# Adding the high and low halves of an attention context block with an fp32 product against two stacked identities

### What does this kernel compute?

```python
scores = jnp.einsum('bqhd,bkhd->bhqk', query, key) * scale
probs = jax.nn.softmax(scores, axis=-1)
ctx = jnp.einsum('bhqk,bkhd->bqhd', probs, v).reshape(b, s, NH * DV)
return jnp.einsum('bsc,oc->bso', ctx, out_w)
```

### What was edited?

A constant `halves` of 128 by 64 is made once: the left and the right half of the identity, added. A product of a block of `o_sb` with it turns the block and adds its two halves. It replaces the transposes and VectorE's sum; VectorE then reads the sums directly from PSUM.

```diff
+        halves = sbuf(top, "halves", [P, LAT])
...
                 dve.wait_ge(pr.ones, 1)
+                nc.vector.tensor_tensor(halves[:, :], ident[:, 0:LAT], ident[:, LAT:P], ALU.add).then_inc(pr.halves, 1)
...
                     dve.wait_ge(at.oT, n + 1)
                     reach(dve, at.cT, n - 1)
-                    o_sum = ctx_tok[n % 2]
-                    nc.vector.reduce_sum(o_sum[:, :, :], C_BANK.rearrange("q (b e l) -> q b l e", b=HG, e=2), AX
-                                         ).then_inc(at.sum, 1)
-                    dve.wait_ge(at.sum, n + 1)
+                    o_sum = C_BANK[:, 0:HG * LAT].rearrange("q (b l) -> q b l", b=HG)
                     nc.vector.reciprocal(rec[:, :], o_sum[:, :, ONE]).then_inc(at.rec, 1)
                     dve.wait_ge(at.rec, n + 1)
-                    nc.vector.tensor_tensor(o_sum[:, :, :], o_sum[:, :, :],
+                    nc.vector.tensor_tensor(ctx_tok[n % 2][:, :, :], o_sum,
                                             rec[:, :].unsqueeze(2).to_broadcast([P, HG, LAT]), ALU.mult
                                             ).then_inc(at.ctx, 1)
...
                     pe.wait_ge(at.oev, n + 1)
+                    if n == 0:
+                        pe.wait_ge(pr.halves, 1)
                     reach(pe, at.shlo, min(n + 3, NG))
                     reach(pe, at.cT_lo, n)
                     for b in range(HG):
                         to = 2 * (b % 2) + b // 2
-                        ins = pe.transpose(C_BANK[:, to * P:(to + 1) * P], o_sb[n % 2][:, b, :], ident[:, :])
+                        ins = pe.matmul(C_BANK[:, to * LAT:(to + 1) * LAT], o_sb[n % 2][:, b, :], halves[:, :],
+                                        start=True, stop=True)
                     ins.then_inc(at.oT, 1)
```

More of the change, by code:

```diff
@@ L152, in __init__ @@
         self.consts = sem("cst_consts")
+        self.halves = sem("cst_halves")
         self.ones = sem("cst_ones")
@@ L266, in __init__ @@
         self.oT = sem("at_oT")
-        self.sum = sem("at_sum")
         self.rec = sem("at_rec")
```

### Where does the old version spend its time?

The page is one execution under the profiler, slowest core; times in us unless marked ns, Lnnn a source line. Parts: engine busy times, 40 slices in busy tenths (PEclk is TensorE's granted clock), DMA queues, the critical chain, the costliest instruction groups (busy, mean ns, idle before and its releaser), DMA issues.

```text
span 338.3 us, 5692 instructions; the slowest of 8 cores (336.3 to 338.3 us)
## 1 busy us (share of the span) xinstructions
PE 323.8 (96%) x1884; PEld 259.4 (77%) x1884; DVE 255.3 (75%) x422; ACT 229.3 (68%) x422; POOL 227.0 (67%) x207
## 2 busy tenths in 40 slices
PE   8999999998699999999999999999998989989996
PEld 7976989986377777787787787877876767768996
DVE  3487888788958797887887878878989957675632
ACT  2657433515468898878887888888878778846342
POOL 3564844756358998887887787888888578533413
PEclk9999999999789999999999999999999999999999
DMA  6999100000000000000000000000000000000010
GB/s 166 322 337 323 59 0 18 0 3 1 0 0 2 0 2 1 0 2 16 0 3 1 3 0 1 2 0 0 2 1 2 1 0 0 3 0 3 0 33 31
DMA packets 4748, 11.37 MB, mean 34 GB/s; under 512 B 624, under 2 KB 3568, under 8 KB 4080
## 3 DMA queue, kind: packets, MB, share of 16 engines
q1 hardware_dynamic: 4432, 10.88, 10.1%
q10 hardware_dynamic: 288, 0.14, 0.1%
HBM read 10.43 MB, written 0.52 MB: 32 GB/s over the span
## 4 chain that ended last, share of the span: by engine, by line
PE 75%; DVE 7%; POOL 6%; issue 6%; ACT 3%; DMA 1%; DVEq 0%; POOLq 0%; ACTq 0%
PE s_pair L1568 21%; PE pre_bank L1518 8%; PE pair L1585 7%; PE pair L1495 6%; PE pair L577 5%; PE pair L1597 4%; PE pre_bank L577 4%; POOL odd_lows L831 3%; PE bank L1631 3%; PE bank L593 3%; PE pre_bank L666 2%; PE s_pair L666 2%; PE bank L1608 2%; POOL even_lows L831 1%; DVE xn L447 1%
## 5 line engine op out<-in xcount | busy, mean ns | idle before, releaser
L1065 ACT ACTIVATE prob<-s_pair,raise_p 128x512 f32<-128x512 f32 x128 | 87.8, 687 | 34.6 <-PE s_pair L1568 30.6
L831 POOL TENSOR_TENSOR odd_lows<-prob,p_hi 128x512 f16<-128x512 f32 x53 | 72.9, 1390 | 24.7 <-ACT p_hi L1077 21.0
L831 POOL TENSOR_TENSOR even_lows<-prob,p_hi 128x512 f16<-128x512 f32 x53 | 72.9, 1387 | 23.2 <-ACT p_hi L1077 17.3
L1313 DVE TENSOR_REDUCE mx<-pre_bank 128x1 f32<-128x1024 f32 x58 | 70.8, 1221 | 19.0 <-PE pre_bank L1518 18.5
L1077 ACT ACTIVATE p_hi<-prob 128x512 fp32r<-128x512 f32 x120 | 75.4, 629 | 0.0
L1568 PE MATMUL s_pair<-q_hi,kst_lo 128*128 128x512 f32 x128 | 52.4, 409 | 1.0 <-DVE mx L1313 0.9
L1568 PE MATMUL s_pair<-q_hi,kst_hi 128*128 128x512 f32 x128 | 50.7, 396 | 0.0
L1568 PE MATMUL s_pair<-q_lo,kst_hi 128*128 128x512 f32 x128 | 50.5, 394 | 0.0
L1585 PE MATMUL pair<-p_hi,vst 128*128 128x512 f32 x128 | 40.1, 395 | 1.0 <-DVE p_hi L1347 1.0
L1518 PE MATMUL pre_bank<-kst_hi,q_hi 128*128 128x512 f32 x116 | 37.9, 408 | 3.0 <-DVE mx L1313 2.9
L1518 PEld LDWEIGHTS pre_bank<-kst_hi,q_hi 128*128 128x128 f32 x116 | 20.6, 190 | 13.6 <-issue 6.8
(11 more groups left out here) (239 smaller groups left out, 779.4 us busy)
## 6 DMA issues: line engine op xcount, KB each, us to landing
qn_raw<-in_qn SPq DMA_DIRECT2D x2, 1024.0 KB, 15.2
ow_raw<-in_ow SPq DMA_DIRECT2D x1, 2048.0 KB, 20.1
kvu<-in_kvu SPq DMA_DIRECT2D x1, 1024.0 KB, 10.8
qp_raw<-in_qp SPq DMA_DIRECT2D x1, 1024.0 KB, 20.8
dn_raw<-in_dn SPq DMA_DIRECT2D x1, 768.0 KB, 14.7
x<-in_x SPq DMA_DIRECT2D x2, 256.0 KB, 4.1
gu_raw<-in_gu SPq DMA_DIRECT2D x2, 256.0 KB, 5.9
gu_raw<-in_gu SPq DMA_DIRECT2D x1, 512.0 KB, 7.2
```

Of the source, the lines that this page charges most:

```text
L831: vec.tensor_tensor(p_lo[n % 2][:, kt, :], prob[:, kt % PROB_BUFS, :], f32(p_hi[:, kt % SPLIT_BUFS, :]), ALU.subtract).then_inc(done, 1)
L1065: nc.scalar.activation(prob[:, kt % PROB_BUFS, :], S_BANK[kt % 2], ACT.Exp, bias=raise_p[:, :], scale=SCALE).then_inc(at.e, 1)
L1313: nc.vector.reduce_max(mx[n % 2][:, b:b + 1], maxima_bank(n, b), AX).then_inc(at.mx, 1)
```

### What were the times without the change?

| what | value |
|---|---|
| median of 3 runs | 340.31 us |
| the profiled execution | 340.12 us, span 338.3 us (slowest core) |
| TensorE matmuls | 323.8 us busy, 96% |
| TensorE weight loads | 259.4 us, 77% |
| VectorE | 255.3 us, 75% |
| ScalarE | 229.3 us, 68% |
| GpSimd | 227.0 us, 67% |
| the chain that ended last | TensorE 75%, VectorE 7%, GpSimd 6%, issue 6%, ScalarE 3% |
| from 120 to 174 us | TensorE 53.95 us busy of 54.00, VectorE 45.03 |
| granted TensorE clock, by core | 0.985 to 0.995 |

### What was predicted before the run?

The prediction took TensorE to bound the kernel where the change acts. It summed 340.3 us + 6.8 us for the weight loads - 2.0 us of returned waits = 345.1 us, range 341.0 to 348.5.

### What happened to the run time?

Change in run time: +1.7%.

The changed kernel takes 345.86 us (median of 4 runs, 345.76 to 346.21) against 340.19 us before (4 runs, 339.94 to 340.34): slower by the factor 1.017, 95% interval 1.0154 to 1.0186. The profiled execution took 346.21 us with a span of 344.4 us; the cores' granted TensorE clock is 0.990 to 0.995, before 0.985 to 0.995.

The account below looks back on a forecast made before the run.

Parts of the forecast that it names:

- TensorE bounds the stretch, so VectorE's sum lies in slack there: Around 210 us the chain of waits is all TensorE's; removing VectorE's 0.68 us sum a group gives nothing by itself.
- A plain fp32 product needs two loads of the dear kind, and these set the pace: Eight loads a group, 0.108 us each above the 82 ns floor, against four transposes: 0.42 us more, 6.8 us altogether.
- Loads that hide, so that a block keeps its 0.11 us: Eight loads a group hide behind each other and the short products; kernel ends near 338.3 us; faster by over 0.2%: 0.11.
- Loads as cheap as a transpose's, 58 ns above the shortest: Half-way case: 8 x 0.058 = 0.46 us a group, no cost, also near 338.3 us; faster by over 0.2%: 0.11.
- Two microseconds come back from TensorE's waits for VectorE: TensorE's waits, 2.3 us for maxima and 1.0 us for a copy, give back 2 us, last normalisation's short wait included.

Follow-up runs that it names:

- TensorE's part alone: Against the kernel before: plain fp32 products with the full 128-column identity replace the transposes, VectorE's sum kept; 346.33 us, 1.0164.
- the half loads: Against the changed kernel: from the second group on, each product loads only the first 64 of a block's 128 query columns as weights; 344.77 us.

### Why was the prediction right, and which term was off?

The forecast was 345.1 us, slower, within 341.0 to 348.5; measured were 345.86 us against 340.19 us. Its terms:

**TensorE bounds the stretch, so VectorE's sum lies in slack there.** This held. In the middle of the attention every piece of the chain is TensorE's, and with VectorE's sum left out and the transposes kept the distance from group to group stayed 13.39 us.

**A plain fp32 product needs two loads of the dear kind, and these set the pace: 8 x 0.108 = 0.86 us a group against 0.44 for four transposes, 6.8 us in all.** This is the main cause of the outcome, and the runs show it. The changed kernel has 128 loads of 191 ns where there were 64 of 140 ns; eight records take 0.84 us of the chain, 0.06 us more pass before the first output product, and a group takes 13.84 us in place of 13.39: 16 x 0.45 = 7.2 us. With TensorE's part alone, VectorE's sum kept, the kernel took 346.33 us. With one load a product (the changed kernel, operands declared fp32r) it took 338.66 us, 7.2 us less than with two, although that load still lasts 190 ns. So the number of loads made the cost, and a single load of the dear kind costs no more than a transpose. It is the load and not the multiplication: with twice the moving columns the pace stayed at 0.111 us a record, with loads of half the columns it fell to 0.058 us. The kernel with the half loads took 344.77 us all the same, as about 0.24 us a group was lost where the width of the loads changes.

**The rivals.** Loads that hide, so that a block keeps its 0.11 us: this fell, as each of a block's two records takes 0.111 us. Loads as cheap as a transpose's, 58 ns above the shortest: this fell too, they last 191 ns. The forecast took the dear kind without a reason that sets a transpose apart, and its measure, the time above the shortest load, does not give the pace of transposes: 58 ns by it, 0.11 us in the chain. No run shows what sets the pace of transposes.

**Two microseconds come back from TensorE's waits for VectorE.** This term was mis-sized: it is 1.4 us. Of the two waits for a maximum near the end of the attention, 1.06 and 1.24 us, only the second went; the first is still 1.08 us and the wait for VectorE's copy still 0.97 us. The short wait of 0.2 us at the last normalisation went as supposed. The step that missed was to take the waits as one sum that shrinks as VectorE gets less to do or more time. They have causes of their own. The first stands behind a copy of ScalarE and two instructions of VectorE (0.60, 1.04 and 1.14 us of the chain, and 0.60, 1.06 and 1.14 after), which the change does not touch. The second was made by one event: VectorE's multiplication in SBUF started 0.16 us after an instruction of GpSimd and ended 0.28 us after it did, 1.42 us in place of 0.42. Either part of the change is enough to end it. With the sum left out, the transposes kept and the multiplication reading from PSUM, it is gone (338.61 us, 1.6 us faster than before). With the sum kept and the fp32 products in place, it is gone as well, because GpSimd's instruction then comes 0.30 us after the multiplication has started. So VectorE's part is worth 1.6 us beside the transposes and little beside the products: 346.33 to 345.86 us in the medians, with ranges that overlap, and 0.3 us in the traces. That GpSimd's instruction holds the multiplication up is read from the times in the traces; no run moved that instruction alone.

The parts add up to 340.2 + 7.2 - 1.4 = 346.0 us. The first term was 0.4 us too small and the second 0.6 us too large, both to the same side, so the result inside the range owes nothing to errors that cancel.

### What carries over to other kernels?

When one engine bounds a stretch, a product that does more work in one instruction is priced by its weight loads first: count the records that this kind of product leaves per call in a row of the same trace, take the load's time above that of the narrowest load, and compare it with what its moving columns stream. Here that gave 0.108 us for a measured 0.111, but it would have given 0.058 us for a transpose that takes 0.11, so check it on a row of the same kind. Moving a sum from an engine with slack to the one that bounds pays only if it adds nothing there: the same sum with one load a product cost TensorE nothing and the kernel gained 1.6 us, at the price of the low bits of the context. A wait that either of two edits removes is to be counted once; look on the timeline of the engine that releases it, and of the engines beside that one, for the one instruction that took longer than its fellows.

### What did the runs show of the hardware that was not expected?

- The first load of 64 fp32 columns behind loads of 128 was not pulled ahead: it started with its own matmul, after 0.37 us in which no load ran, and the first matmul came 0.56 us after the products ahead of it started, against 0.46 us with full loads. The first full load after them was exposed too. A cheaper load cost nearly what it saved.
- VectorE's multiplication with a broadcast factor took 423 to 426 ns in every one of 16 groups when it read from PSUM, also while GpSimd was at work. Reading from and writing to the same SBUF tile, it took 424 to 427 ns when no GpSimd instruction was running at its start, and otherwise it ended 0.28 to 0.30 us after that instruction did: in the kernel before 586 ns at the median and 1,420 at most on the slowest core.
